# Chunk-by-chunk down products and normalisation in the last row of a decoder layer

**Trace summary.** One profiled execution on the slowest core, in us unless ns is written; L12 is line 12 of the kernel. 1 busy time (PEld: TensorE's weight loads), 2 busy tenths in 40 slices (PEclk: granted clock), 3 DMA queues, 4 the chain that ended last, 5 costly groups with the idle time before them and its releaser, 6 DMA issues.

```text
span 1494.8 us, 19704 instructions
## 1 busy us (share of the span) xinstructions
PE 1425.0 (95%) x7360; PEld 1168.8 (78%) x7360; DVE 822.0 (55%) x1510; ACT 395.4 (26%) x676; POOL 237.0 (16%) x196
## 2 busy tenths in 40 slices
PE   6999999999999998665999999999999999999997
PEld 5888888888888887453888888888888888888885
DVE  4778787878787877959225234243253343423412
ACT  4323232322222223213212222222222222222221
POOL 5130302020202022436102001001020010010100
PEclk9999999999999999665999999999999999999998
DMA  6000201010101012647001001001010010020000
GB/s 238 28 1 8 77 13 71 19 65 25 59 28 56 28 51 85 183 105 187 28 1 39 28 0 67 0 0 67 0 42 25 0 67 0 1 66 0 28 1 28
DMA packets 40637, 67.95 MB, mean 45 GB/s; under 512 B 9184, under 2 KB 9312, under 8 KB 40448
## 3 DMA queue, kind: packets, MB, share of 16 engines
q1 hardware_dynamic: 40608, 67.56, 14.3%
HBM read 51.82 MB, written 15.73 MB: 45 GB/s over the span
## 4 chain that ended last, share of the span: by engine, by line
issue 50%; POOL 3%; DVE 2%; PE 1%; DMA 0%; ACT 0%; SPq 0%; POOLq 0%; DVEq 0%; ACTq 0%
POOL x2b L1336 2%; DVE w_new L232 1%; POOL ln_rs L1322 0%; PE pxa L1024 0%; DMA mask_s<-in_mask 0%; PE pxa L1054 0%; DVE x_tok L1262 0%; DVE x_tok L1247 0%; DVE bn6b L1252 0%; POOL wd_l L247 0%; DVE w_new L236 0%; PE pup L1003 0%; ACT wd_h L241 0%; PE pup L1005 0%; SPq L180 0%
## 5 line engine op out<-in xcount | busy, mean ns | idle before, releaser
L1177 DVE TENSOR_TENSOR hid_l<-hid,hid_h 128x512 fp32r<-128x512 f32 x128 | 95.0, 742 | 452.4 <-ACT hid_h L1137 452.1
L1136 ACT ACTIVATE hid<-pup,bup_s 128x512 f32<-128x512 f32 x128 | 88.1, 688 | 529.5 <-PE pup L1005 529.5
L1003 PE MATMUL pdn<-wd_h,hid_h 128*128 128x512 f32 x512 | 206.2, 403 | 0.0
L1003 PE MATMUL pup<-x_h,w_h 128*128 128x512 f32 x512 | 202.7, 396 | 0.0
L1004 PE MATMUL pup<-x_h,w_l 128*128 128x512 f32 x512 | 202.3, 395 | 0.0
L1004 PE MATMUL pdn<-wd_h,hid_l 128*128 128x512 f32 x512 | 202.3, 395 | 0.0
L1005 PE MATMUL pdn<-wd_l,hid_h 128*128 128x512 f32 x512 | 202.2, 395 | 0.0
L1005 PE MATMUL pup<-x_l,w_h 128*128 128x512 f32 x512 | 202.1, 395 | 0.0
L387 PE MATMUL acc<-w_h,x_h 128*128 128x512 f32 x256 | 104.1, 407 | 13.7 <-POOL x_l L849 10.4
L740 DVE RECIPROCAL sc_T<-sc_T 128x512 f32<-128x512 f32 x32 | 107.1, 3347 | 16.1 <-ACT sc_T L627 16.1
L1003 PEld LDWEIGHTS pup<-x_h,w_h 128*128 128x128 f32 x512 | 96.6, 189 | 22.6
(11 more groups left out here) (156 smaller groups left out, 2462.8 us busy)
## 6 DMA issues: line engine op xcount, KB each, us to landing
x_tok<-in_x SPq DMA_DIRECT2D x8, 1024.0 KB, 5.2
out<-z_out SPq DMA_DIRECT2D x30, 256.0 KB, 2.1
x_raw<-in_xT SPq DMA_DIRECT2D x7, 1024.0 KB, 7.1
x_scratch<-x_tok SPq DMA_DIRECT2D x7, 1024.0 KB, 4.4
x_tok<-x_scratch SPq DMA_DIRECT2D x7, 1024.0 KB, 5.5
x_raw<-in_qup SPq DMA_DIRECT2D x16, 256.0 KB, 4.7
qk_tok<-in_sup SPq DMA_DIRECT2D x32, 128.0 KB, 4.7
x2b<-in_qdn SPq DMA_DIRECT2D x16, 256.0 KB, 4.3
```

The lines of the kernel that those rows point to most:

```text
L1003: nc.tensor.matmul(dst, lh, rh, start=first, stop=False)
L1136: nc.scalar.activation(hid[:, f % 2, :], pup[f % 2][:, :], ACT.Relu, bias=bup_s[:, f:f + 1])
L1177: return nc.vector.tensor_tensor(dst, a, hi.bitcast(F32), ALU.subtract)
```

**Timings so far.**

- median of 3 runs: 1499.06 us (1497.33 to 1500.18)
- profiled execution, its own time: 1496.57 us
- its span: 1494.8 us
- TensorE matmul (PE) busy: 1425.0 us, 95%
- VectorE (DVE) busy: 822.0 us, 55%
- ScalarE (ACT) busy: 395.4 us, 26%
- GpSimd (POOL) busy: 237.0 us, 16%
- granted TensorE clock, mean: 0.967 of full speed

**Computes.**

```python
x = _layernorm(x + _L0_attn_ref(x, ...))
x = _layernorm(x + _L0_xattn_ref(x, ctx_2048, mask))
x = _layernorm(x + _L0_ffn_ref(x, ...))
# _L0_ffn_ref, H = 2048, w_up and w_down dequantised:
y1 = x1 @ w_up + b_up + x1 @ w_up_lora_a @ w_up_lora_b
x2 = relu(y1)
y2 = x2 @ w_down + b_down + x2 @ w_down_lora_a @ w_down_lora_b
```

**Patch.** In the last row the down products of blocks 12 to 15 are held back until all up products are done, and then run chunk by chunk, with the four blocks of a chunk one after the other. `hid_h` and `hid_l` get four slots in place of two; rows before the last keep the waits of two slots. Each chunk of the last row goes through sum, statistics, power, scaling and store by itself, with one power on GpSimd for each chunk. The reserved DMA scratch is set to 1024 bytes per partition.

```diff
-        NHID = 2
+        NHID = HELD = 4
@@ tensor
+            def down_held(b, c):
+                ts = slice(c * P, (c + 1) * P)
+                for f in range(NF - HELD, NF):
+                    if c == 0:
+                        pe.wait_ge(hidl_done, NF * b + f + 1)
+                    last = split3(pdn[c][:, :], hid_h[:, f % NHID, ts], hid_l[:, f % NHID, ts], wd_h[:, f, :],
+                                  wd_l[:, f, :], False, f == NF - 1)
+                last.then_inc(dn_chunk, 1)
...
                     beside(f)
+                    if not xattn and f > NF - HELD:
+                        continue
                     if ffn:
                         down(b, f - 1)
...
-                    if ffn and k:
+                    if ffn and k and xattn:
                         down(b, NF - 1, ([0, 1], [2], [3])[k - 1])
+                if not xattn:
+                    for c in range(NC):
+                        down_held(b, c)
@@ scalar, relu, and in the same way vector, hid_lo
-                    act.wait_ge(dn_done, NF * b + f - 1)
+                    act.wait_ge(dn_done, NF * b + f + 1 - held)
...
-                        relu(b, f)
+                        relu(b, f, 2 if xattn else HELD)
@@ vector
-                        if not xattn:
-                            last = sum_stats(b, c)
...
+                if not xattn:
+                    dve.wait_ge(x2b_done, b + 1)
+                    for c in range(NC):
+                        dve.wait_ge(dn_chunk, (NC - 1) * b + c + 1)
+                        nc.vector.tensor_tensor(x2b[:, c, :], pdn[c][:, :], x2b[:, c, :], ALU.add).then_inc(pdn_free, 1)
+                        link(sum_stats(b, c))
+                        link(nc.vector.bn_aggr(fn_mv[:, c, :], bn6[:, c, :]))
+                        nc.vector.tensor_scalar(fn_ve[:, c:c + 1], fn_mv[:, c, 1:2], EPS, None,
+                                                ALU.add).then_inc(fnve_done, 1)
+                        dve.wait_ge(fnrs_done, b + c + 1)
+                        if c < 2:
+                            dve.wait_ge(z_free[c % 2], 16 * (2 * b + 1))
+                        nc.vector.tensor_scalar(z_slot(xattn, c), x2b[:, c, :], fn_mv[:, c, 0:1], fn_rs[:, c:c + 1],
+                                                ALU.subtract, ALU.mult).then_inc(z_done, 1)
@@ gpsimd
-                if ffn:
+                for c in range(0 if xattn else NC):
+                    pool.wait_ge(fnve_done, b + c + 1)
+                    nc.gpsimd.tensor_tensor(fn_rs[:, c:c + 1], fn_ve[:, c:c + 1], half2[:, c:c + 1],
+                                            ALU.pow).then_inc(fnrs_done, 1)
+                if ffn and xattn:
                     pool.wait_ge(fnve_done, b + 1)
@@ kernel
-    nc = _bacc.Bacc("TRN2", target_bir_lowering=False, num_devices=1)
+    nc = _bacc.Bacc("TRN2", target_bir_lowering=False, num_devices=1, dynamic_dma_scratch_size=1024)
```

More of the change, by code:

```diff
@@ L1127, in _, with relu @@
         def _(act):
-            def relu(b, f):
+            def relu(b, f, held=2):
                 if f == 0 and first_row(b):
@@ L1214, in sum_stats, with hid_lo @@
                 return nc.vector.bn_stats(bn6[:, c, :], x2b[:, c, :])
-            def hid_lo(b, f):
+            def hid_lo(b, f, held=2):
                 dve.wait_ge(hid_done, NF * b + f + 1)
                 if f >= 2 or not first_row(b):
-                    dve.wait_ge(dn_done, NF * b + f - 1)
+                    dve.wait_ge(dn_done, NF * b + f + 1 - held)
                 sub(hid_l[:, f % NHID, :], hid[:, f % 2, :], hid_h[:, f % NHID, :]).then_inc(hidl_done, 1)
@@ L1266, in part @@
                     if ffn:
-                        hid_lo(b, f)
+                        hid_lo(b, f, 2 if xattn else HELD)
                     beside(f)
@@ L1290, in part @@
                     hid_lo(r, 0)
[L1291 to L1294, removed]
+                if ffn and xattn:
+                    for c in range(NC):
+                        last = sum_stats(b, c)
                     link(last)
@@ L1302, in part @@
                     hid_lo(r, 1)
-                if ffn:
+                if ffn and xattn:
                     dve.wait_ge(fnrs_done, b + 1)
                     for c in range(NC):
-                        if xattn or c < 2:
-                            dve.wait_ge(z_free[c % 2], 16 * (2 * b + 1 + c // 2))
+                        dve.wait_ge(z_free[c % 2], 16 * (2 * b + 1 + c // 2))
                         nc.vector.tensor_scalar(z_slot(xattn, c), x2b[:, c, :], fn_mv[:, c, 0:1], fn_rs[:, c:c + 1],
                                                 ALU.subtract, ALU.mult).then_inc(z_done, 1)
-                assert link.n == LINKS_X * xattn + LINKS_F * ffn
+                if not xattn:
+                    dve.wait_ge(x2b_done, b + 1)
+                    for c in range(NC):
+                        dve.wait_ge(dn_chunk, (NC - 1) * b + c + 1)
[9 more added lines that the diff above has]
+                                                ALU.subtract, ALU.mult).then_inc(z_done, 1)
+                links = LINKS_X * xattn + LINKS_F * ffn if xattn else 2 * NC
+                assert link.n == links
             run(dve, part)
```

**After the run.**

| | before | after |
|---|---|---|
| median | 1498.63 us (1497.33 to 1501.87, 6 runs) | 1493.93 us (1492.18 to 1496.31, 6 runs) |
| profiled execution, its own time | 1496.57 us | 1496.31 us |
| its span | 1494.8 us | 1494.5 us |

What follows compares the result with a forecast made beforehand. The prediction took VectorE's serial chunk chain, not TensorE, to pace the last row's tail. Gains of 0.9 us (earlier end) plus 0.5 us (last store), near 1.5 us, with TensorE's 0.4 us loss included, gave 1497.6 us, range 1495.2 to 1499.8.

Steps and rivals of the forecast that it cites:

- the time ahead of the last row stays: Rows before the last: order of work as before, so the earlier 1470 us were expected to stay as they are.
- VectorE's serial chain and not TensorE sets the end: Last row's tail: VectorE needs about 3.5 us a chunk, more than TensorE's 2.8 us, so VectorE sets the pace.
- TensorE would wait for the low half of block 15: Last row, first chunk's block 15 products: operand ready 2.19 us after the last up product, needed at 2.10; 0.4 us added.
- about 3.5 us: VectorE's time per last-row chunk, add through scaling: 3.11 us, less about 0.2 for three other aggregations, plus 0.5 for scaling.
- an earlier end of the last scaling: End of VectorE's chain in the last row: four chunks from 1476.65 end near 1490.65, against 1491.59 before; 0.9 us gained.
- chunk 0: First chunk of the last row: complete on TensorE near 1476.6, with VectorE's four chunks starting from 1476.65.
- the lone last store: End of the last row: the last store goes alone instead of in a bunch of four, saving about 0.5 us.
- one column might cost more: Slower case, last-row chain: costlier one-column power or VectorE-GpSimd hops at 4.6 us a chunk; end about 3 us later; slower chance 0.04.

**Why the kernel became faster, and why by more than was forecast.**

The main cause: the held order (the down products of the last four inner blocks done after all up products, one chunk of 128 tokens after the other) lets VectorE begin the closing work of the last row 7.9 us before TensorE starts its last product, where it was 1.6 us before; and the normalisation by chunk lets the first three of the four chunks be normalised and sent to their stores, one by one, ahead of the last one. From the last event that both kernels share (ScalarE's first ReLU instruction for inner block 12 of the last row) to the end of the span the kernel went from 32.55 to 28.55 us, 4.0 us less. The medians are 4.7 us apart, with an interval that reaches from about 3 to 6 us, so the 4.0 us are all that has to be explained, and the other 0.7 us are within the uncertainty.

**Both halves are needed.** In the same stretch, holding the products alone saved 1.7 us (median 2.3 us below before). Normalising by chunk alone cost 2.1 us (median 2.1 us above before). Together they save 4.0 us, where the two alone add up to a loss of 0.4 us. The reason is VectorE's chain of about 2.95 us a chunk, which waits once for GpSimd in each. In the old order the four chunks' last products are 0.7 us apart (three products of 0.233 us), so the chain is still in its first chunk when TensorE starts its last product, and the last add starts 7.25 us after that product; in the held order they are 2.8 us apart, and the last add starts 0.96 us after it.

**The steps of the forecast that held.** It said that the time ahead of the last row stays; with the larger buffers and the smaller scratch alone the kernel took 1498.49 us against 1498.65, a ratio of 1.0003 (0.9994 to 1.0012). It said that VectorE's serial chain and not TensorE sets the end; the add of the last chunk does wait for the scaling of the one ahead of it, though by only half a microsecond. It saw that TensorE would wait for the low half of block 15, at 0.4 us; it lost 0.27 us.

**The step that failed** is the size of one term: "about 3.5 us" for a chunk on VectorE. It was 2.95 us. The forecast took the power on GpSimd from the row of before, 1.01 us, though that was for four columns and the changed kernel does one column at a time; on one column it took 0.56 us. Because the chain is serial, those 0.45 us count once for each of four chunks. With the power put back to four columns for each chunk, a chunk took 3.40 us, the stretch 30.39 us in place of 28.55, and the kernel 1496.41 us. That is 1.84 us out of the 2.56 us by which the forecast (1.44 us: 0.94 for an earlier end of the last scaling and 0.5 for its store) missed the 4.0 us of the trace. The 3.40 us are also what the forecast's own terms add up to: 3.11 us from an add to the end of the power, less 0.2 for aggregations, plus 0.5 for the scaling is 3.41 us, so the other steps of a chunk were sized rightly. The rest is small: the sum was rounded up from 3.41 to "about 3.5", which makes up the 0.3 us that the four chunks were still too long; chunk 0 began 0.2 us sooner; and the lone last store saved 0.73 us in place of 0.5.

The Trainium skill's "GPSIMD Engine Reference", section "3.1 Elementwise — side-by-side cycle accounting", splits a GpSimd instruction into a dispatch and a price for each element, and gives 4497 ns for an add of 2048 elements to a partition. The traces agree with such a split in kind: 0.56 us for one column and 1.01 us for four, which is less than four times as much. The price is another one, though. By that add, three more columns would cost about 7 ns (an estimate from the page's figure); the trace has 450 ns for three columns of power, and the measurement decides.

**What could be read before, and wasn't.** The row that was used showed the power's shape, four columns, and the diff showed one column. The trace of before also has rows of the right shape: its first phase has 32 powers on one column, and 29 of them took 0.55 to 0.56 us (the other three 0.93 to 0.95 us). One of them, in the timeline of before, waits for a small step of VectorE just as the changed kernel's do:

```profile
108.17 0.55 POOL L865 TENSOR_TENSOR ab<-ab,half 128x1 f32<-128x1 f32 x1 [3.57 <-DVE ab L718]
```

With 0.55 us in place of 1.01 us the forecast's own terms give 2.95 us for a chunk, which is what was measured. The forecast only worried that one column might cost more, and named nothing that could make a chunk shorter.

**What to carry to other kernels.**

A closing normalisation that waits for the last product can be hidden under the products if the accumulations are ordered so that the output chunks end one after the other, each about as far from the next as the closing work of one chunk takes; splitting the closing work without that spacing makes it slower. A term that stands in a serial chain is multiplied by the number of turns, so its price must be taken for the shape that it will have, not for the shape in the old row; a row of that shape may stand elsewhere in the same trace. And when two profiled executions differ by microseconds in stages that are alike, compare them from the last event that both share.

**What the runs showed of the hardware that was not expected.**

GpSimd's power on 128x4 took 1.01 us in the last row of before, and on 128x1 0.55 to 0.56 us in every turn of the last row of after: 0.15 us a column and about 0.41 us besides, from two points only. The shape alone does not set the price, though. In the closing normalisations of the seven earlier rows the same 128x4 power took 1.48 us each time, and there VectorE begins the low half of a hidden block just ahead of it. In the timeline of before:

```profile
1403.32 0.69 DVE L1177 TENSOR_TENSOR hid_l<-hid,hid_h 128x512 fp32r<-128x512 f32 x1
...
1403.40 1.48 POOL L1327 TENSOR_TENSOR fn_rs<-fn_ve,half 128x4 f32<-128x4 f32 x1 [20.50 <-DVE fn_ve L1300]
```

In the last row VectorE has nothing to do beside the power. That VectorE's work is what makes the power longer is not shown: no run changes it alone.

Four stores of 256 KB issued within 1.8 us took 2.2 and 2.7 us to landing (medians of two), and the same stores about 3 us apart 2.0 us each.

The time to the common mark differed by up to 3.7 us between six profiled executions (1462.25 to 1465.95 us), without any change to the code ahead of it apart from the placement of buffers and the smaller scratch. The difference arises ahead of the closing normalisation of the first row. Its power starts here, in the timelines of before and of after:

```profile
811.33 1.48 POOL L1327 TENSOR_TENSOR fn_rs<-fn_ve,half 128x4 f32<-128x4 f32 x1 [20.47 <-DVE fn_ve L1300]
```

```profile
815.03 1.48 POOL L1357 TENSOR_TENSOR fn_rs<-fn_ve,half 128x4 f32<-128x4 f32 x1 [20.49 <-DVE fn_ve L1312]
```

From there to the mark it is 650.92 us in both, and 650.85 to 651.12 us in the other four. What varies ahead of it is not known.
